# Setup at the head of each engine's program instead of in a block of its own, and the first weights loaded in halves

**Trace summary.** The page is one execution under the profiler, slowest core; times in us unless marked ns, Lnnn a source line. Parts: engine busy times, 40 slices in busy tenths (PEclk is TensorE's granted clock), DMA queues, the critical chain, the costliest instruction groups (busy, mean ns, idle before and its releaser), DMA issues.

```text
span 2405.3 us, 44055 instructions
## 1 busy us (share of the span) xinstructions
PE 2214.3 (92%) x16144; PEld 1543.1 (64%) x16144; DVE 1557.6 (65%) x4247; ACT 1348.8 (56%) x3784; POOL 848.4 (35%) x1010
## 2 busy tenths in 40 slices
PE   7749999999999999999999999999999999998897
PEld 5536666766668566675667665676666756667465
DVE  4566686586766866677665767558675676656642
ACT  4417573665647645476554756466564764546442
POOL 2313461145510644107531256114561054510630
PEclk9869999999999999999999999999999999999899
DMA  4000001010010000100001100000001000010001
GB/s 147 27 0 1 1 1 36 19 32 1 1 45 10 31 1 1 53 31 3 1 5 50 32 1 1 27 28 32 1 1 45 10 32 1 1 44 2 31 1 49
DMA packets 24561, 50.44 MB, mean 21 GB/s; under 512 B 3284, under 2 KB 3868, under 8 KB 23964
## 3 DMA queue, kind: packets, MB, share of 16 engines
q1 hardware_dynamic: 24348, 47.62, 6.1%
HBM read 45.52 MB, written 2.10 MB: 20 GB/s over the span
## 4 chain that ended last, share of the span: by engine, by line
PE 77%; DVE 11%; ACT 5%; POOL 4%; issue 2%; DVEq 0%; ACTq 0%
PE ps L1450 10%; PE ps L1471 10%; PE ps L639 5%; PE ps L656 5%; PE ps L594 5%; PE ps L834 4%; PE ps L1388 4%; PE ps L872 4%; PE ps L1483 4%; PE ps L1405 4%; PE ps L765 3%; PE ps L748 3%; PE ps L1343 2%; PE ps L801 2%; PE ps L1354 2%; POOL rn L1693 2%
## 5 line engine op out<-in xcount | busy, mean ns | idle before, releaser
L1012 POOL TENSOR_TENSOR rstd<-ve,half_neg 128x4 f32<-128x4 f32 (+1 forms) x56 | 66.9, 1195 | 984.6 <-DVE ve L993 984.6
L1471 PEld LDWEIGHTS ps<-wbuf,QK 128*128 128x128 f32 x2048 | 265.9, 191 | 108.2 <-issue 99.9
L1266 POOL TENSOR_TENSOR E<-E,ri 128x512 f32<-128x512 f32 x240 | 247.8, 1042 | 184.3 <-DVE ri L1065 184.2
L1574 ACT ACTIVATE QK<-ps,cols 128x512 f32<-128x512 f32 x256 | 172.9, 687 | 211.1 <-PE ps L1450 210.8
L1450 PE MATMUL ps<-h2T,wbuf 128*128 128x512 f32 x512 | 277.2, 630 | 0.2
L1700 POOL TENSOR_TENSOR work<-work,ri 128x128 f32<-128x128 f32 x480 | 231.8, 508 | 120.8 <-DVE ri L1623 120.0
L1471 PE MATMUL ps<-wbuf,QK 128*128 128x128 f32 x2048 | 270.2, 275 | 0.0
L895 ACT ACTIVATE E<-ps,nm 128x256 f32<-128x256 f32 x480 | 225.5, 484 | 64.2 <-DVE nm L1058 64.0
L1534 ACT ACTIVATE work<-ps,nm 128x128 f32<-128x128 f32 x480 | 198.5, 425 | 99.4 <-DVE nm L1614 99.4
L1693 POOL TENSOR_TENSOR rn<-ss,half_neg 128x8 f32<-128x8 f32 x120 | 195.2, 1638 | 160.1 <-DVE ss L1599 159.3
L1058 DVE TENSOR_REDUCE nm<-ps 128x2 f32<-128x512 f32 x256 | 168.9, 684 | 24.1 <-PE ps L639 22.5
(11 more groups left out here) (280 smaller groups left out, 4502.8 us busy)
## 6 DMA issues: line engine op xcount, KB each, us to landing
wbuf<-in_w SPq DMA_DIRECT2D x128, 256.0 KB, 3.2
xT<-in_xT SPq DMA_DIRECT2D x8, 256.0 KB, 3.5
xr<-in_xr SPq DMA_DIRECT2D x8, 256.0 KB, 4.2
bias_t<-in_bias_t SPq DMA_DIRECT2D x1, 2048.0 KB
out_y<-xn SPq DMA_DIRECT2D x8, 256.0 KB, 2.0
wqkv<-in_wqkv SPq DMA_DIRECT2D x1, 1536.0 KB
wo<-in_wo SPq DMA_DIRECT2D x2, 512.0 KB, 9.2
rows<-in_rows SPq DMA_DIRECT2D x1, 531.0 KB, 7.2
```

What stands on the lines that cost most here:

```text
L1266: nc.gpsimd.tensor_tensor(L.E[:, g % 4, :, :], L.E[:, g % 4, :, :], L.ri[:, g, :].unsqueeze(2).broadcast_to((P, NT, S)), ALU.mult)\
L1471: last = nc.tensor.matmul(bank2[2 + x % 2][:, t * P:(t + 1) * P], hid[:, x % 2, c, t * P:(t + 1) * P], w2[:, x % WB, c, :], start=(c == 0) ...
```

**Old kernel.**

| what | value |
|---|---|
| measured time, median of 3 | 2405.09 us (2404.09 to 2405.84) |
| profiled execution: its own time / its span | 2407.1 us / 2405.3 us |
| TensorE matmul busy | 2214.3 us (92%) |
| VectorE busy | 1557.6 us (65%) |
| ScalarE busy | 1348.8 us (56%) |
| GpSimd busy | 848.4 us (35%) |
| mean granted TensorE clock | 0.968 of full |

**Task.**

```python
x = L0_attn_hidden_states                                    # (16, 256, 128)
x = _layernorm(x + _L0_attn_ref(x, Wq, Wkv, Wo, bo))         # 16 heads of 64: softmax(q k^T * 64**-0.5) v, then Wo
x = _layernorm(x + _L0_ffn_ref(x, signatures_raw, knot_values, ...))
                                                             # tile routing, spline, gates from knot_values
x = _layernorm(x + _L1_attn_ref(x, ...))                     # linear + windowed attention, gated
x = _layernorm(x + _L1_ffn_ref(x, ...))                      # causal attention of 16 heads, then 8 gated experts

# inside _L0_ffn_ref, from weights alone:
q = where(signatures_raw > 0.3, 1, where(signatures_raw < -0.3, -1, 0))
sigs = signatures_raw + (q - signatures_raw)                 # (64, 128)
cluster_sigs = sign(sigs.reshape(8, 8, 128).mean(axis=1))
```

**Modification.** The setup's block is taken away, and with it the point where all engines meet. Its work is put at the head of each engine's program in the one block that is left, and semaphores are waited for where each thing is first used. The query and key weights are loaded in halves of 8 heads: low halves and identity first, then `xT` and the high halves, then columns and signatures, then the value weights, then rows, `xr` and `wo0`, then all else. TensorE transposes query low and key low after the first three loads, and query high and key high after the next three. The first four projection steps of a lane wait for two of ScalarE's copies, the others for four. The two high groups go to banks that the projections don't use. The rounding of signatures works in `win` instead of `GQ`, so it no longer waits for the transposes; each VectorE instruction of the setup is now linked to the one before by a semaphore. Four of VectorE's setup instructions (identity in bf16 and the knot table) move into part 0, behind lane a's last projection copy.

```diff
-        w_qk = sem("w_qk")
-        w_small = sem("w_small")
-        w_first = sem("w_first")
+        w_low = sem("w_low")
+        w_high = sem("w_high")
+        w_cols = sem("w_cols")
+        w_v = sem("w_v")
+        w_rows = sem("w_rows")
         w_rest = sem("w_rest")
-        w_second = sem("w_second")
         setup_pool = sem("setup_pool")
         setup_dve = sem("setup_dve")
         a_ready = sem("a_ready")
         a_copied = sem("a_copied")
 
-        qk_loads = [(wqT, d["wqT"]), (wkT, d["wkT"])]
-        small_loads = [(cols[:, :], d["cols"]), (rows[:, :], d["rows"]), (ident[:, :], d["ident"]),
-                       (router[:, CL:CL + TILES], d["sigT"])]
-        first_loads = [(xT[:, :, :], d["xT"][0, :, :, :]), (xr[:, :, :], d["xr"][0, :, :, :]),
-                       (wv0[:, :], d["wv0"]), (wo0[:, :, :], d["wo0"])]
+        HB = NH // 2
+        low_loads = [(wqT[:, 0:HB, :], d["wqT"][:, 0:HB, :]), (ident[:, :], d["ident"]),
+                     (wkT[:, 0:HB, :], d["wkT"][:, 0:HB, :])]
+        cols_loads = [(cols[:, :], d["cols"]), (router[:, CL:CL + TILES], d["sigT"])]
+        high_loads = [(xT[:, :, :], d["xT"][0, :, :, :]), (wqT[:, HB:NH, :], d["wqT"][:, HB:NH, :]), (wkT[:, HB:NH, :], d["wkT"][:, HB:NH, :])]
+        v_loads = [(wv0[:, :], d["wv0"])]
+        rows_loads = [(rows[:, :], d["rows"]), (xr[:, :, :], d["xr"][0, :, :, :]), (wo0[:, :, :], d["wo0"])]
         rest_loads = [(cw1[:, :], d["cw1"]), (cw2[:, :], d["cw2"]), (tbl[:, :], d["tbl"]),
                       (w1a[:, :, :], d["w1a"]), (wg1[:, :, :], d["wg1"]), (wg2[:, :], d["wg2"]),
-                      (wo1[:, :], d["wo1"]), (bias_t[:, :, :, :], d["bias_t"])]
-        second_loads = [(wqkv[:, :, :], d["wqkv"]), (wo2[:, :, :], d["wo2"]), (gate_w[:, :], d["gate_w"]),
-                        (b2[:, :], d["b2"])]
-
-        with nc.Block(no_gpsimd_drain=True) as block:
...
-                dve.wait_ge(w_small, 16 * len(small_loads))
-                nc.vector.tensor_copy(ident_bf[:, :], ident[:, :])
-                nc.vector.tensor_scalar(half_bg2[:, :], col("bg2"), 0.5, None, ALU.mult)
-                link(nc.vector.tensor_scalar(inv_t[:, :], col("temp"), 1e-6, None, ALU.add))
-                link(nc.vector.reciprocal(inv_t[:, :], inv_t[:, :]))
-                link(nc.vector.tensor_tensor(kqs[:, :], col("qs", 0, NC), col("ks", 0, NC), ALU.mult))
...
-                dve.wait_ge(a_ready, 4)
-                sig = router[:, CL:CL + TILES]
-                q, low = raw[:, 0:TILES], raw[:, TILES:2 * TILES]
-                nc.vector.tensor_scalar(q, sig, 0.3, None, ALU.is_gt)
...
-            @block.tensor
-            def _(pe):
-                pe.wait_ge(w_qk, 16 * len(qk_loads))
-                pe.wait_ge(w_small, 16 * len(small_loads))
-                for u in range(4):
-                    for j in range(8):
-                        last = nc.tensor.transpose(bank1[u][:, j * DH:(j + 1) * DH],
-                                                   (wqT, wkT)[u // 2][:, 8 * (u % 2) + j, :], ident[0:DH, 0:DH])
-                    last.then_inc(a_ready, 1)
...
+        A_BANK = [bank1[0], bank1[1], bank1[3], bank2[3]]
+        SETUP_POOL, SETUP_DVE = 6, 25
+
+        def setup_sync(sp):
+            for dst, src in low_loads:
+                sp.dma_start(dst, src).then_inc(w_low, 16)
+            for dst, src in high_loads:
+                sp.dma_start(dst, src).then_inc(w_high, 16)
+            for dst, src in cols_loads:
+                sp.dma_start(dst, src).then_inc(w_cols, 16)
+            for dst, src in v_loads:
+                sp.dma_start(dst, src).then_inc(w_v, 16)
+            for dst, src in rows_loads:
+                sp.dma_start(dst, src).then_inc(w_rows, 16)
+            for dst, src in rest_loads:
+                sp.dma_start(dst, src).then_inc(w_rest, 16)
+
+        def setup_pe(pe):
+            pe.wait_ge(w_low, 16 * len(low_loads))
+            for u in range(4):
+                if u == 2:
+                    pe.wait_ge(w_high, 16 * len(high_loads))
+                for j in range(HB):
+                    last = nc.tensor.transpose(A_BANK[u][:, j * DH:(j + 1) * DH],
+                                               (wqT, wkT)[u % 2][:, HB * (u // 2) + j, :], ident[0:DH, 0:DH])
+                last.then_inc(a_ready, 1)
+
+        def setup_act(act):
+            for u in range(4):
+                act.wait_ge(a_ready, u + 1)
+                nc.scalar.activation(W0[:, u % 2, (u // 2) * 512:(u // 2 + 1) * 512], A_BANK[u], ACT.Copy,
+                                     scale=(DH ** -0.5, 1.0)[u % 2]).then_inc(a_copied, 1)
+            act.wait_ge(w_cols, 16 * len(cols_loads))
+
+        def setup_pool_consts(pool):
+            for n, (ap, value) in enumerate(((half_neg[:, :], -0.5), (vlin1[:, :, 1, :], 1.0), (gel[COMP:COMP + 1, :], 1.0),
+                                             (VW[:, :, :, :, WD], 1.0), (causal[:, :], 0.0))):
+                nc.gpsimd.memset(ap, value).then_inc(setup_pool, 1)
+                pool.wait_ge(setup_pool, n + 1)
+            nc.gpsimd.affine_select(out=causal[:, :], in_=causal[:, :], compare_op=ALU.is_ge, fill=CAUSAL_FILL,
+                                    base=0, pattern=[[-1, P]], channel_multiplier=1).then_inc(setup_pool, 1)
+            pool.wait_ge(w_rows, 16 * len(rows_loads))
+
+        class SetupLink:
+
+            n = 0
+
+            def __call__(self, dve, ins):
+                self.n += 1
+                ins.then_inc(setup_dve, 1)
+                dve.wait_ge(setup_dve, self.n)
+
+        setup_link = SetupLink()
+
+        def setup_cols(dve):
+            link = setup_link
+            dve.wait_ge(w_cols, 16 * len(cols_loads))
+            link(dve, nc.vector.tensor_scalar(half_bg2[:, :], col("bg2"), 0.5, None, ALU.mult))
+            link(dve, nc.vector.tensor_scalar(inv_t[:, :], col("temp"), 1e-6, None, ALU.add))
...
+            sig = router[:, CL:CL + TILES]
+            raw = win[:, :, :].rearrange("p t n -> p (t n)")
+            q, low = raw[:, 0:TILES], raw[:, TILES:2 * TILES]
+            link(dve, nc.vector.tensor_scalar(q, sig, 0.3, None, ALU.is_gt))
+            link(dve, nc.vector.tensor_scalar(low, sig, -0.3, None, ALU.is_lt))
...
+            total, neg = raw[:, 128:128 + CL], raw[:, 136:136 + CL]
+            link(dve, nc.vector.tensor_tensor(total, by[:, 0, :], by[:, 1, :], ALU.add))
+            for t in range(2, TPC):
+                link(dve, nc.vector.tensor_tensor(total, total, by[:, t, :], ALU.add))
+            link(dve, nc.vector.tensor_scalar(neg, total, 0.0, None, ALU.is_lt))
+            link(dve, nc.vector.tensor_scalar(total, total, 0.0, None, ALU.is_gt))
+            link(dve, nc.vector.tensor_tensor(router[:, 0:CL], total, neg, ALU.subtract))
+
+        def setup_rows(dve):
+            link = setup_link
+            dve.wait_ge(w_rows, 16 * len(rows_loads))
+            dve.wait_ge(w_low, 16 * len(low_loads))
+            k = row("knots")
+            link(dve, nc.vector.tensor_copy(ident_bf[:, :], ident[:, :]))
+            link(dve, nc.vector.tensor_copy(knot_tab[:, 0, :], k[:, 0:KN - 1]))
+            link(dve, nc.vector.tensor_tensor(knot_tab[:, 1, :], k[:, 1:KN], k[:, 0:KN - 1], ALU.subtract))
+            link(dve, nc.vector.tensor_copy(knot_tab[:, 2, :], row("jlo")))
+            assert link.n == SETUP_DVE
...
                         pe.wait_ge(sem_of(L, "proj_dve" if v % 2 else "proj_act"), upto(("proj_dve" if v % 2 else "proj_act") + L.tag, 6 * m + v // 2 + 1))
                     if u == 0 and n:
                         pe.wait_ge(s["y1_ready"], upto("y1_ready", n))
+                    if not upto("x1tr"):
+                        if u == 8:
+                            pe.wait_ge(w_v, 16 * len(v_loads))
+                        pe.wait_ge(a_copied, 2 if u < 4 else 4)
                     first_proj(pe, L.bank[u % 3], b, u).then_inc(sem_of(L, "proj"), 1)
 
             for u in range(HP + 2):
...
                     weights0_T(pe, L, n, 2 * u - 1)
             yield
             pe.wait_ge(sem_of(L, "ot"), upto("ot" + L.tag, NC * (n + 1)))
+            if not upto("x1tr"):
+                pe.wait_ge(w_rows, 16 * len(rows_loads))
             out_proj(L.bank[0], L.OT, wo0).then_inc(sem_of(L, "wo_done"), 1)
 
         def first_pe(pe, both):
...
             yield
             if not both:
                 pe.wait_ge(w_rest, 16 * len(rest_loads))
+                pe.wait_ge(setup_dve, SETUP_DVE)
+                pe.wait_ge(setup_pool, SETUP_POOL)
             pe.wait_ge(s["x1_ready"], upto("x1_ready", 1))
             transposed(bank1[2], x1).then_inc(s["x1tr"], 1)
             yield
...
             else:
                 yield from first_heads_act(act, first_a, 0, 0, 0)
             yield
+            if not both:
+                act.wait_ge(setup_dve, SETUP_DVE)
             act.wait_ge(s["x1tr"], upto("x1tr", 1))
```

(31 more changed lines are left out.)

**Estimate beforehand.** The prediction took the first 45 us to be bound by a chain of loads, transposes, meeting and projections, with TensorE nearly always busy from the projections on. Sum: 2405.1 - 6.5 - 0.8 + 0.9 = 2398.7 us, between 2396.2 and 2401.6.

**Effect.** The kernel needs nearly the same time, 0.24% less.

The changed kernel took 2399.52 us in the median of 20 runs (2394.14 to 2410.36), the kernel before 2405.63 us in 20 runs beside it. The ratio is 0.9976, with a 95% interval of 0.9970 to 0.9982: about 6.1 us less. In two later sessions the same changed kernel was at 0.9973 (0.9962 to 0.9984) and 0.9970 (0.9960 to 0.9980) of the kernel before, 6.9 and 6.4 us less by the medians.

What follows compares the result with a forecast made beforehand.

Steps and rivals of the forecast that it cites:

- the main cause: First 45 us: loads land, TensorE transposes, all engines meet, only then projections start; starting these earlier moves the whole rest forward.
- the earlier start: First projection on TensorE: claimed to start at about 11.5 us instead of 18.01 us, 6.5 us less.
- the slow start of TensorE: First matmuls on TensorE, 400 against 222 ns later: transposes take part of the slow stretch, 0.8 us less.
- the moved instructions: Four VectorE setup instructions behind a projection copy where TensorE already waits for VectorE: claimed 0.9 us more.
- The rival of the prediction: Halves no sooner, TensorE equally slow, first bank delayed by VectorE: 2405 us, slightly slower; chance of slower 0.02.
- its first condition: At the first loads: the halves, on 64 partitions only, arrive no sooner than the six loads did (10.73 us).
- the missing pause: Between transposes and projections on TensorE: running on without a pause was the reason given for 0.8 us less.

**Why the prediction was right, and where its steps were off.**

Forecast were 2398.7 us (2396.2 to 2401.6) and a gain of over 0.2%; measured were 2399.52 us and 0.24%, with an interval of 0.18 to 0.30% that reaches below the 0.2%. The time is in the range, the direction is right, and the main cause is the one named. Of the three terms, the earlier start (6.5 us) and the slow start of TensorE (0.8 us) were mis-sized and the moved instructions (0.9 us) were read wrongly; a loss behind the start was not in the sum. That the time came within 0.8 us is partly luck, as shown below.

**The main cause.** The time was saved because the first projection no longer waits for all engines to meet behind the setup, and because the transposes ahead of it start sooner. Before, TensorE had ended its transposes at 14.38 us and started the projections at 18.01 us. Two lines of before, ScalarE's last copy and the last instruction of VectorE's chain on the signatures:

```profile
14.41 0.60 ACT L401 ACTIVATE W<-ps 128x512 f32<-128x512 f32 x1 [0.26 <-PE ps L393]
...
17.25 0.17 DVE L385 TENSOR_TENSOR router<-GQ 128x8 f32<-128x8 f32 x1
```

TensorE needed at most the copy (done at 15.01 us) and stood for the chain (till 17.42 us), whose result nothing reads before about 100 us, and for the meeting itself. With the loads left whole and in their old order, and the rest of the change kept, the projections start at 14.20 us and the kernel takes 2401.11 us against 2405.74, 4.6 us less. The halved loads in their new order bring the start from 14.20 to about 12 us, and 2398.89 us in the same session. With the meeting put back and the halves kept the kernel takes 2402.28 us, and TensorE stands 3.44 us till 0.60 us after VectorE has ended. So the meeting is worth 3.4 us beside the halves and at most 4.6 us without them, of 6.9 us in all; whether that is half of the gain or two thirds depends on which is taken away first. From the projections on TensorE has hardly a gap until it has worked off the heads of pair 0 (21.6 of 22 us busy from 38 to 60 us, 20.0 of 20 from 60 to 80), so the lead was handed on whole: 7.5 to 7.8 us at the load of the next pair's input and, by the first profile, 7.5 us at the VectorE addition that ends the heads (93.04 against 100.54 us). The rival of the prediction, by which nothing would be left, fell at its first condition: the low halves were there at 6.50 us, where the six loads of before had come at 10.73, and VectorE waited 2.26 us for the first bank instead of delaying it.

**The start: forecast 11.5 us, measured 12.07, 11.96 and 11.31 us in three profiles.** The forecast took the landing time of the query and key weights before, 8.8 us, and added 320 KB for `xT` and the identity at 424 GB/s, a rate read from 18 to 22 us. That is 0.8 us and gave 9.6 us; they were there at 10.2, 10.1 and 9.4 us. While the query and key weights arrive, the DMA line of the changed kernel's first 40 us, in slices of 1 us, shows 194 to 231 GB/s, and 307 to 459 only behind 10 us:

```profile
GB/s 0 0 195 223 197 219 231 194 202 221 414 390 403 394 307 361 451 459 426 410 442 393 430 430 393 385 139 0 0 0 0 0 0 0 0 0 0 0 254 266
```

At about 210 GB/s, 320 KB are 1.6 us and not 0.8, which is about the delay of the first two profiles. These weights lie on 64 partitions, 0 to 63. The Trainium skill, page "SBUF — State Buffer", section "Door 1: The DMA port swizzle", says that bit 6 of the partition number picks between the two ports of a cluster, so such a transfer reaches 8 of the 16 ports. By that rule half of the full rate is to be expected; the trace agrees with about 210 against 400 GB/s. No run moved the same bytes to 128 partitions at this time, so that the partitions are the cause is not shown. Either way the rate has to be read where the same loads are under way.

**The slow start of TensorE: forecast 0.8 us less, measured 1.57 us, and not by the missing pause.** The first 44 projection matmuls took 12.67 us before and 11.10 us after (10.92 and 11.60 us in the other two profiles of the changed kernel). The same 44 take 9.76 us when TensorE is kept at work on constants while it waits for the loads. So the kernel before paid 2.9 us and the changed one pays 1.2 to 1.8 us, and TensorE's own earlier work is what shortens the slow stretch. The reason given for the 0.8 us, that the transposes now run into the projections without a pause, is not borne out. With the meeting put back and the halves kept, a pause of 3.44 us stands between the two and the group still takes 11.24 us. With whole loads and no pause it takes 12.20 us. So the missing pause was worth 0.47 us with whole loads and nothing clear of the spread with halves; the rest came with the halves, whose transposes begin at 6.50 us instead of 10.73. What is slow in TensorE there stays open: the granted clock reads 1.00 in every window of the first 30 us.

**The moved instructions: forecast 0.9 us more, measured nothing.** Four VectorE instructions were moved out of the setup, behind a projection copy for which, by the prediction, TensorE waits. But TensorE's wait was for a copy of lane b, at 44.5 us before (37.0 us after), and the four instructions stand behind the last one of lane a, at 29.84 to 30.67 us after. There VectorE has nothing to do: it then waits another 0.65 us for TensorE. At the same place before it had waited 1.32 us. Two lanes share the line number of that copy, and the lane has to be read from the tile.

**The step from a lead of 7.5 us to 6.1 us.** The three terms add up to 6.5 + 0.8 - 0.9 = 6.4 us, and 5.94 + 1.57 - 0 = 7.51 us were measured at the start, 1.1 us more. What the sum left out is that a lead is not carried to the end unchanged: by the medians 6.1 us arrived. The two errors cancel nearly, and that is luck. In three profiles of the same program, with leads of 7.51, 7.80 and 7.77 us where SyncE issues the load of the next pair's input (37 us), the lead at the first store of the output (490 us) was 11.98, 3.81 and 7.86 us. TensorE has long idle stretches between 96 and 160 us, where its granted clock falls to 0.5, and short ones again near 370 and 660 us. How long the busy time around 170, 380 and 670 us is at half clock changes from one execution to the next: the mean granted clock between 360 and 400 us was 0.96, 0.83 and 0.91 of full. The Trainium skill, page "TensorE: Matmul & The Clock Gate", section "What's actually happening", says of the window in which the clock gate watches activity that it is free-running and "doesn't reset when your kernel starts". The three profiles fit that rule, since the same instructions at nearly the same times met different clocks (sixteen matmuls took 3.78 us at 162.97 us in one profile and 2.05 us at 161.43 us in another), but no run here set the two against each other on purpose. The 36 runs of the changed kernel fall into groups: 3 at 2394 to 2395 us, 28 at 2398 to 2402, 4 at 2404 and one at 2410, with mean granted clocks of 0.970, 0.967 to 0.968, 0.965 and 0.963. Of 24 runs of the kernel before in one session, 23 are at 2404 to 2407 us with a clock of 0.967 to 0.968. Why 7.5 to 7.8 us in the profiles are 6.1 to 6.9 us in the medians stays open. One part may be that the profile of before is itself a slow one of its group (2407.1 us against a median of 2405.7), so that leads against it come out too long. But that can't be all of it: with whole loads the medians give more than the lead (4.6 against 4.28 us), and with TensorE kept at work they give 2.0 us less (7.9 against 9.92 us).

**What to carry to other kernels.**

In this kernel a meeting of all engines cost about 0.6 us (0.59 to 0.61 in three profiles) plus the wait for the slowest of them. List what each engine does ahead of it, SyncE's issuing of loads too, and ask which of it the next step really needs. Where TensorE is busy from there on, a microsecond of earlier start is a microsecond of lead, as far as that busy stretch goes; how much of it reaches the end has to be measured (7.5 to 7.8 us of lead became 6.1 to 6.9 us, 9.92 became 7.9). Where its clock changes between executions by several microseconds, one profile can't price a change of 0.25%; markers early in the trace and medians of many runs can. A reason for a term should be tested apart from its size: here the slow start gave back more than forecast, but not for the reason given.

**What was unexpected of the hardware.**

- The same program, with its first projection at 12.07 and 11.96 us, had spans 9.7 us apart (2392.8 and 2402.5 us), by the granted clock: 0.83 against 0.96 between 360 and 400 us, 0.86 against 0.93 between 650 and 700 us.
- With nine extra matmuls of constants while it waited for loads, TensorE did 16 transposes in 1.21 instead of 1.97 us and the first 44 projection matmuls in 9.76 instead of 11.10 us, while the granted clock read 1.00 in both.
- With VectorE's chain taken out of the meeting, SyncE's issuing of the loads lasted till 13.54 us, 1.15 us longer than any other engine's setup, and TensorE went on 0.61 us after it.
- With a pause of 3.44 us between transposes and projections the first 44 projection matmuls were as fast (11.24 us) as without it (10.92 to 11.60 us).
